# A fused attention and mixture-of-experts layer on one core: where the last batch's shared FFN result lives, and how expert weights, x1 rows and final tiles are buffered

**Profiler page.** One profiled execution on the slowest core, in us unless ns is written; L12 is line 12 of the kernel. 1 busy time (PEld: TensorE's weight loads), 2 busy tenths in 40 slices (PEclk: granted clock), 3 DMA queues, 4 the chain that ended last, 5 costly groups with the idle time before them and its releaser, 6 DMA issues.

```text
span 2573.5 us, 30181 instructions
## 1 busy us (share of the span) xinstructions
PE 1955.8 (76%) x11666; PEld 778.1 (30%) x11666; DVE 2020.1 (78%) x2892; ACT 1958.1 (76%) x1277; POOL 454.5 (18%) x331
## 2 busy tenths in 40 slices
PE   7789888887688888866988887688888766887600
PEld 4433233332122322211322322123223244666500
DVE  4497887888989899999889899999889864334265
ACT  2498998888999999999999999999999710112221
POOL 1010100101400000042010001400000012347731
PEclk9899999899899999989999999999999966988955
DMA  6325243334120212212020213122110127458877
GB/s 210 125 70 203 70 168 115 129 131 146 38 79 27 78 47 79 94 52 99 13 84 27 92 30 117 40 80 74 37 54 17 45 68 182 115 139 208 182 227 238
DMA packets 181959, 259.26 MB, mean 101 GB/s; under 512 B 22200, under 2 KB 162104, under 8 KB 173624
## 3 DMA queue, kind: packets, MB, share of 16 engines
q1 hardware_dynamic: 167328, 237.83, 27.9%
q0 software_dynamic: 12288, 18.88, 4.1%
q10 hardware_dynamic: 2200, 0.60, 0.1%
HBM read 187.25 MB, written 70.03 MB: 100 GB/s over the span
## 4 chain that ended last, share of the span: by engine, by line
ACT 34%; PE 30%; DVE 18%; DMA 7%; issue 6%; POOL 4%; SPq 1%; DVEq 0%; POOLq 0%; ACTq 0%
ACT TB L1001 31%; PE ps L827 10%; DVE TB L1310 7%; PE ps L733 5%; PE ps L771 4%; PE ps L778 4%; DVE TB L1334 4%; DMA out<-TB 2%; DVE st L1049 1%; DVE TB L1308 1%; DMA y_rows<-ZB 1%; PE ps L799 1%; PE ps L881 1%; POOL rs L1464 1%; POOL ve L1462 1%
## 5 line engine op out<-in xcount | busy, mean ns | idle before, releaser
L1001 ACT ACTIVATE TB<-ZB,nzk 128x2048 f32<-128x2048 f32 x937 | 1792.5, 1992 | 137.4 <-PE ps L827 91.0
L827 PE MATMUL ps<-TB,V 128*32 128x512 f32 x8192 | 1091.4, 630 | 311.3 <-DVE TB L1310 295.8
L1310 DVE TENSOR_SCALAR TB<-TB 128x2048 f32<-128x2048 f32 x937 | 1135.6, 1234 | 130.3 <-ACT TB L1001 126.4
L827 PEld LDWEIGHTS ps<-TB,V 128*32 128x32 f32 x8192 | 203.8, 111 | 1036.2 <-DVE TB L1310 673.4
L1462 POOL TENSOR_SCALAR ve<-mv 128x4 f32<-128x4 f32 x64 | 81.8, 1278 | 1249.7 <-DVE mv L1053 1249.7
L771 PE MATMUL ps<-XF,wsgu 128*128 128x512 f32 x512 | 258.9, 635 | 8.6 <-ACT XF L959 5.6
L1334 DVE SCALAR_TENSOR_TENSOR TB<-ZB,kz 128x2048 f32<-128x2048 f32 x87 | 215.0, 2471 | 5.2 <-PE ps L827 5.2
L1028 ACT ACTIVATE ZB<-ps 128x128 f32<-128x128 f32 x64 | 17.7, 277 | 205.4 <-PE ps L920 205.4
L771 PEld LDWEIGHTS ps<-XF,wsgu 128*128 128x128 f32 x512 | 93.0, 198 | 161.3 <-issue 141.4
L1308 DVE TENSOR_SCALAR TB<-TB,kz 128x2048 f32<-128x2048 f32 x87 | 122.9, 1413 | 0.0
L1464 POOL TENSOR_TENSOR rs<-ve,mhalf 128x4 f32<-128x4 f32 x64 | 112.3, 1755 | 5.3
(11 more groups left out here) (159 smaller groups left out, 1593.2 us busy)
## 6 DMA issues: line engine op xcount, KB each, us to landing
ZB<-zq_rows SPq DMA_DIRECT2D x64, 1024.0 KB, 7.3
scr<-fused_w SPq DMA_DIRECT2D x48, 512.0 KB, 3.5
TB<-in_egu_w SPq DMA_DIRECT2D x64, 256.0 KB, 3.4
TB<-y_rows SPq DMA_DIRECT2D x26, 512.0 KB, 5.0
fused_w<-TB SPq DMA_DIRECT2D x4, 2048.0 KB, 6.6
y_rows<-zero SPq DMA_DIRECT2D x16, 512.0 KB, 4.9
TB<-in_edn_w SPq DMA_DIRECT2D x64, 128.0 KB, 4.1
scr<-x_rows SPq DMA_DIRECT2D x14, 512.0 KB, 4.6
```

Source lines behind the costliest of these rows:

```text
L827: ins = pe.matmul(ps[c][32 * j:32 * j + 32, :], V[:, o:o + 32], tile(t)[:, 512 * c:512 * c + 512], start=(kb == 0), stop=(kb == KB - 1))
L1001: act.activation(tile(e), zrow(head), ACT.Abs, bias=nzk[b][:, kb * H + g:kb * H + g + 1], scale=1.0).then_inc(s_abs, 1)
L1310: dve.tensor_scalar(T, T, 1.0, 1.0, ALU.min, ALU.subtract).then_inc(s_bump, 1)
```

**Starting point.**

| what | number |
|---|---|
| median of three executions | 2580.52 us |
| the profiled execution's own time | 2574.84 us |
| its span in the trace | 2573.5 us |
| busy: PE, DVE, ACT, POOL | 1955.8, 2020.1, 1958.1, 454.5 us |
| `TB<-h_rows,ZB` gathers, GpSimd's queue | 64 of them |
| `y_rows<-ZB` scatters, GpSimd's queue | 64 of them |
| `TB<-in_egu_w` and `TB<-in_edn_w` loads | 64 each, 256 KB and 128 KB |

**Reference program.**

```python
# x: (4, 2048, 256); 64 experts, top 8, capacity 128; shared FFN width 512
x = x + layernorm(bump_attention(layernorm(x)))        # gives x1
def ffn(h):                                            # h = layernorm(x1), per batch of rows
    gu = h @ shared_gate_up_w
    shared = silu(gu[:, :Is]) * gu[:, Is:] @ shared_down_w
    shared = shared * sigmoid(h @ shared_gate_w)
    w, idx = top_k(softmax(h @ gate_w), 8)             # w is then divided by its sum
    slot = minimum(position of the token in its expert, 128)
    buf = zeros(E, 129, H).at[idx, slot].set(h)
    gu_e = einsum('ech,ehf->ecf', buf, expert_gate_up_w)
    out_e = einsum('eci,eih->ech', silu(gu_e[..., :I]) * gu_e[..., I:], expert_down_w)
    y = sum over the token's experts of out_e[idx, slot] * w    # dropped where the position is 128 or more
    return y + shared
x = x + layernorm(ffn(layernorm(x)))
```

**Patch.**

- The shared FFN result of the last batch stays in SBUF, in its own tile for each block (`y_of(b, k)`); its rows of `Y[0]` are set to zero in the first batch, and the final pass adds the tile to the last four groups on the VectorE.
- The 30 remaining units of the shared FFN go into every second expert step, one unit each, in place of two units a step from the first.
- Scatters alternate between the two copies from the first expert; before, the first 14 all went into `Y[1]`.
- Expert weights have 14 places instead of 6, and six experts are asked for early in the tail; nine x1 groups are loaded ahead of the x1 and h stores, in place of eight behind the routing's stores, and the other seven go into buffers of their own.
- The running counts are read back in five steps instead of one: 48 rows first, and four for each block of the last batch as it is stored.
- The final pass has 14 sets of tiles instead of 5, loads 9 groups ahead, and does not wait for a store before it loads until the 15th group.

```diff
@@ timetable: rows of Y set to zero in the first batch
-        sy += [(12 + 14 * i, "zero", i) for i in range(NTILE // 4)]
+        sy += [(12 + 12 * i, "zero", i) for i in range(NTILE // 4 + 4)]
...
 def shared_in_step(n):
     o = tail_shared()
-    return o[2 * (n + 1):2 * (n + 1) + 2]
+    return o[n // 2:n // 2 + 1] if n >= 0 and n % 2 == 0 else []
...
+        def y_of(b, k):
+            return view(T0, 1024 * k, [[256, 4], [1, 256]]) if b == last else view(S0, 1024, [[256, 4], [1, 256]])
...
         NX = 6
         AHEAD = NX - 2
+        wplace = [view(S0, 1040 + 768 * i, [[1, 768]]) for i in range(4)] + [view(T0, 14720 + 768 * i, [[1, 768]]) for i in range(2)]
+        wplace += [view(T0, 6144 + 768 * i, [[1, 768]]) for i in range(2)] + [view(T0, 8192 + 768 * i, [[1, 768]]) for i in range(6)]
+        NW = len(wplace)
...
         def chain_of(n):
-            return n % 2 if n >= 14 else 1
+            return n % 2
...
         NF = 5
         NG = NTILE // 4
+        NX1 = 9
+        NY = 14
+        AHEAD_Y = 9
...
         def sync_tail():
             b = last
             for k in range(4):
                 sync_stage("a", b, k)
-            for k in range(4):
-                sync_stage("x1", b, k)
-                sync_stage("h", b, k)
-            for k in range(4):
-                sync_stage("cum", b, k)
-                sync_stage("w2", b, k)
-            sync_stage("y", b, 0)
-            for k in range(4):
-                sp.wait_ge(q_cum[k], 64)
-            for h in range(2):
-                sp.dma_start(CS[64 * h:64 * h + 64], CUM[32 * h:32 * h + 32].rearrange("e i t -> i e t")).then_inc(q_cs, 16)
...
-            for n in range(AHEAD):
-                sync_expert(n)
-            for i in range(len(x1s)):
-                sp.dma_start(x1s[i], X1v[i]).then_inc(q_px, 16)
...
+            for n in range(6):
+                sync_expert(n)
...
+            for n in range(9):
+                sync_x1(n, q_px)
+            for k in range(4):
+                sync_stage("x1", b, k)
+                sync_stage("h", b, k)
+            for h in range(2):
+                sync_cum(h, 0, 48)
...
+            for k in range(5):
+                if k < 4:
+                    sync_stage("cum", b, k)
+                if k:
+                    sp.wait_ge(q_cum[k - 1], 64)
+                    for h in range(2):
+                        sync_cum(h, 44 + 4 * k, 48 + 4 * k)
...
+            for n in range(2, NE - NW + 2):
+                sync_expert(n + NW - 2)
...
+            for n in range(AHEAD_Y):
                 sync_load(n)
             for n in range(NG):
                 sp.wait_ge(s_fo, n + 1)
-                sp.dma_start(outv[n], yt[n % NF][0]).then_inc(q_o[n % NF], 16)
-                if n + NF < NG:
-                    sync_load(n + NF)
+                sp.dma_start(outv[n], yt[n % NY][0]).then_inc(q_o2 if n < NG - NY else q_o, 16)
+                if n + AHEAD_Y < NG:
+                    sync_load(n + AHEAD_Y)
...
         def sync_load(n):
-            else:
-                sp.wait_ge(q_o[s], 16 * (n // NF))
+            if n == NY:
+                sp.wait_ge(q_o2, 16 * (NG - NY))
             for c in range(2):
-                sp.dma_start(yt[s][c], Yv[c][n]).then_inc(q_f[s], 16)
-            if n >= len(x1s):
-                sp.dma_start(yt[s][2], X1v[n]).then_inc(q_f[s], 16)
+                sp.dma_start(yt[n % NY][c], Yv[c][n]).then_inc(q_f[n], 16)
+            if n >= NX1:
+                sync_x1(n, q_f[n])
...
         def vector_sum(n, v):
+            if n >= 12:
+                dve.tensor_tensor(t, t, y_of(last, n - 12), ALU.add).then_inc(s_fs, 1)
```

More of the change, by code:

```diff
@@ L407, in act_of @@
         def act_of(b):
-            return view(T0, 0, [[512, 4], [1, 512]]) if b == last else view(X0, 2048, [[512, 4], [1, 512]])
-        def y_of(b):
-            return view(T0, 2048, [[256, 4], [1, 256]]) if b == last else view(S0, 1024, [[256, 4], [1, 256]])
+            return view(T0, 4096, [[512, 4], [1, 512]]) if b == last else view(X0, 2048, [[512, 4], [1, 512]])
+        def y_of(b, k):
+            return view(T0, 1024 * k, [[256, 4], [1, 256]]) if b == last else view(S0, 1024, [[256, 4], [1, 256]])
         def routing(b, k):
@@ L470, in build @@
         AHEAD = NX - 2
-        q_ew = [sem(f"q_ew{i}") for i in range(NX)]
+        wplace = [view(S0, 1040 + 768 * i, [[1, 768]]) for i in range(4)] + [view(T0, 14720 + 768 * i, [[1, 768]]) for i in range(2)]
+        wplace += [view(T0, 6144 + 768 * i, [[1, 768]]) for i in range(2)] + [view(T0, 8192 + 768 * i, [[1, 768]]) for i in range(6)]
+        NW = len(wplace)
+        q_ew = [sem(f"q_ew{i}") for i in range(NW)]
         q_xe = [sem(f"q_xe{i}") for i in range(NX)]
@@ L478, in build @@
         WX = 8192
-        wgu = [view(W1, WX + 768 * i, [[256, 2], [1, 256]]) for i in range(NX)]
-        wdn = [view(W1, WX + 768 * i + 512, [[1, 256]]) for i in range(NX)]
+        wgu = [view(w, 0, [[256, 2], [1, 256]]) for w in wplace]
+        wdn = [view(w, 512, [[1, 256]]) for w in wplace]
         xe = [view(W1, WX + 4608 + 320 * i, [[1, 320]]) for i in range(NX)]
@@ L484, in build @@
         ae = [view(E0, 2048 + 128 * i, [[1, 128]]) for i in range(2)]
-        x1s = [view(ZB[:, 0:1], 1024 * i, [[256, 4], [1, 256]]) for i in range(8)]
+        x1s = [rows4(view(ZB[:, 0:1], 1024 * i, [[256, 4], [1, 256]])) for i in range(8)]
+        x1s += [[a[:, :] for a in nzk]]
+        x1s += [rows4(view(wsgu[:, 0, 0:1], 1024 * i, [[256, 4], [1, 256]])) for i in range(2)]
+        x1s += [rows4(view(wsdn[:, 0, 0:1], 0, [[256, 4], [1, 256]]))]
+        x1s += [rows4(view(E0, 1024 * i, [[256, 4], [1, 256]])) for i in range(4)]
         def chain_of(n):
-            return n % 2 if n >= 14 else 1
+            return n % 2
         def added_before(n):
@@ L497, in build @@
         NG = NTILE // 4
-        q_f = [sem(f"q_f{i}") for i in range(NF)]
-        q_o = [sem(f"q_o{i}") for i in range(NF)]
+        NX1 = 9
+        NY = 14
+        AHEAD_Y = 9
+        q_f = [sem(f"q_f{i}") for i in range(NG)]
+        q_o, q_o2 = sem("q_o"), sem("q_o2")
         s_fs, s_nm, s_fa, s_fo = sem("s_fs"), sem("s_nm"), sem("s_fa"), sem("s_fo")
-        yt = [[view(a_, o + 1024 * c, [[256, 4], [1, 256]]) for c in range(3)]
-              for a_, o in [(T0, 4096 * i) for i in range(4)] + [(S0, 0)]]
-        nm = [view(E0, 4 * i, [[1, 4]]) for i in range(NF)]
+        yt = [[view(a_, o + 1024 * c, [[256, 4], [1, 256]]) for c in range(2)]
+              for a_, o in [(T0, 2048 * i) for i in range(2, 8)] + [(a_, 2048 * i) for a_ in (S0, V[:, 0:1], ctxn[:, 0, 0:1], X0)
+                                                                 for i in range(2)]]
+        nm = [view(bw[:, 0, 0:1], 4 * i, [[1, 4]]) for i in range(NG)]
         def fetched(n):
-            s = n % NF
-            return 16 * sum(3 if i >= len(x1s) else 2 for i in range(s, n + 1, NF))
+            return 48 if n >= NX1 else 32
         def sync_program():
@@ L553, in sync_stage @@
             elif what == "zero":
-                sp.dma_start(Yv[1][b], view(zero[:, 0:1], 0, [[0, 4], [1, 256]])).then_inc(q_zy, 16)
+                rows = Yv[1][b] if b < NTILE // 4 else Yv[0][b - 4]
+                sp.dma_start(rows, view(zero[:, 0:1], 0, [[0, 4], [1, 256]])).then_inc(q_zy, 16)
             elif what == "x":
@@ L617, in sync_stage @@
                 sp.wait_ge(empty[kk], m + 1)
-                sp.dma_start(Yv[0][4 * b + k], y_of(b)).then_inc(q_y, 16)
+                sp.dma_start(Yv[0][4 * b + k], y_of(b, k)).then_inc(q_y, 16)
         def sync_expert(n):
-            s = n % NX
-            if n >= NX:
-                k, m = use["ed", n - NX]
+            s = n % NW
+            if n >= NW:
+                k, m = use["ed", n - NW]
                 sp.wait_ge(full[k], m + 1)
@@ L626, in sync_expert, with sync_x1, sync_cum @@
             sp.dma_start(wdn[s], edn_w[order[n]]).then_inc(q_ew[s], 16)
+        def sync_x1(n, done):
+            if n == 8:
+                for i in range(4):
+                    sp.dma_start(x1s[n][i], X1v[n][:, i, :]).then_inc(done, 16)
+            else:
+                r = x1s[n][0]
+                sp.dma_start(view(r, 0, [[256, 4], [1, 256]]), X1v[n]).then_inc(done, 16)
+        def sync_cum(h, i, j):
+            sp.dma_start(CS[64 * h + i:64 * h + j],
+                         CUM[32 * h:32 * h + 32, i:j].rearrange("e i t -> i e t")).then_inc(q_cs, 16)
         def sync_tail():
@@ L631, in sync_tail @@
                 sync_stage("a", b, k)
+            sp.wait_ge(q_y, 192)
+            for k in range(4):
+                sp.wait_ge(q_h[k], 48)
+                sp.wait_ge(q_w2[k], 48)
+                sp.wait_ge(q_cum[k], 48)
+            for n in range(6):
+                sync_expert(n)
+            for o in range(NB * H - 4, NB * H):
+                for w in row_used(o):
+                    sp.wait_ge(*w)
+            for n in range(9):
+                sync_x1(n, q_px)
```

(102 more changed lines are left out.)

**Estimate beforehand.** GpSimd, DMA and TensorE, all nearly full, were to bound the experts, and DMA the final pass. Gains of 45, 6 and 17 us off 2580.5 gave some 2513, put at 2516 us for the shared DMA; range 2486 to 2548.

**Effect.** Faster: a run takes 3.4% less time than it did.

The kernel after took 2490.78 us (median of four executions, 2489.66 to 2492.04 us), against 2580.08 us for the kernel before (four executions, 2575.98 to 2582.21 us). The ratio is 0.966, with a 95% interval of 0.964 to 0.968: 89 us faster. The profiled execution has a span of 2489.1 us, 84.4 us less than that of before.

The account below looks back on a forecast made before the run.

Parts of the forecast that it names:

- All three gains: In the tail: 45 us from the experts, 6 us from the head, 17 us from the final pass, 68 us together.
- Expert stage: Tail, from known slots to last scatter: spreading the shared units gives 3.6 us an expert, gain 45 us.
- Head: Tail, read of the counts: split, its last piece takes about half of 14.21 us, gain 6 us.
- Final pass: Tail, after the last scatter: 14 sets remove waits for 7 us stores, near 295 GB/s, gain 17 us.
- The way to the other side: Expert stage: early loads delay h stores, TensorE at half clock, all gains lost, about 2590 us; chance of slower 0.03.

**Why the time fell in the predicted range, and where the steps were off.**

The forecast was 2516 us, 64 us faster, with a range of 2486 to 2548 us. The kernel came out at 2490.78 us, 89 us faster, near the low end. All three gains were put too low: 68 us together, against 94 us between the two traces, of which an attention that ended 10 us later took back some. It was the width of the range that held the time, and not the sum. The main cause of the gain is the laying of the last batch's shared FFN units over the 64 expert steps, which pays because the shared result stays on chip and so leaves both copies of the sum open to scatters: with the units alone put back to the front, the changed kernel took 2536.76 us, 46 us more. The second cause is the final pass without waits for stores: with five sets of tiles in place of 14 it took 2516.04 us, 25 us more.

**Expert stage, predicted 45 us, measured 52 us in the two traces.** The step said that TensorE, full of shared units, starved GpSimd in the early steps, and that spread units would fill TensorE's later idle time. The traces bear it out: the 80 us from 2200 us on went from 20 gathers and scatters to 45, and TensorE is busy 39.1 and 38.9 of 40 us in the middle. I expected 3.6 us an expert from GpSimd, DMA and TensorE all being nearly full. By the busy times it was TensorE that was full: from 2200 to 2360 us it is busy 152.5 of 160 us and GpSimd 114.4, and the DMA share is 0.8, where it reaches 1.09 in the final pass; with 6 weight places in place of 14 the time stays at 2491.20 us. That TensorE alone sets the pace is read from the trace and was not tried. From the first scatter at 2174.2 us to the last at 2394.6 us it is 3.5 us an expert, where it was 4.2 us before (2184.6 to 2449.7 us). The Trainium skill ("Perfetto Trace Analysis", section "Optimization Strategy") says that where the most contended engine changes over time, interleaving the stretches may help; this case agrees, with 46 us for it in the changed kernel.

**What the prediction left out: the two copies and the shared result kept on chip.** The step put the whole gain of the expert stage down to the spreading. The kernel before with the units spread, and for that all scatters but the last in one copy, took 2618.52 us, 38 us slower than before. There a scatter into the copy that holds the shared result has to wait until all of that result is stored, near step 60, so that the rest queue on the other copy. Scatters into one copy follow each other at 4.6 to 5.0 us, and an expert step of the changed kernel takes 3.5 us. The Trainium skill ("DMA: Bandwidth & Descriptors", section "Rules for kernel authors") says that an accumulating DMA beside another access of the same bytes can lose a write, and to wait for the earlier one's semaphore. No run here shows a lost write; what the runs show is the price of the wait, 100.2 us of GpSimd's time in that kernel, against 3.4 us in the changed one with its two chains. What the shared result kept on chip is worth without the second chain was not tried. With only the first 14 scatters put back on one chain, the changed kernel took 2500.15 us, 9 us more.

**Head, predicted 6 us, measured 13 us.** The step said that the read of the counts, 14.21 us in one piece, would be split and its last piece take half of that. It took 4.59 us, but behind a store of the last counts of 4.64 us, which the old order hid: there the sync queue reached the read only 10 us after the last count, behind the wait for the routing weights and a store of the shared result. The new order brings the counts first, and from last count to landed read it is 11.3 us instead of 24.2. The step missed the queue's order. This is read from the two traces; it was not tried alone.

**Final pass, predicted 17 us, measured 29 us.** The mechanism was right: loads that wait for a store of some 7 us. With the sets cut to five it takes 118.6 us, with loads only five groups ahead but 14 sets it stays at 90.2 us. The size was off because I took 0.9 for the DMA share that could be reached, near 295 GB/s. The share went to 1.09, with 365 GB/s, nearly the same GB/s per share as before (335 against 330). So the transfers did not hold the pass at 295 GB/s; what then set the pace was VectorE, busy 39.4 of 40 us at 4.7 us a group and on the chain almost without a gap. The Trainium skill ("Perfetto Trace Analysis", section "Identifying the Most-Contended Engine") takes occupancy as a fair measure of how close VectorE is to its limit, and these 39.4 of 40 us agree. The sum had a slip too: the 27.5 MB it divided by GB/s were counted in units of 1024 times 1024 bytes, while the trace has 28.84 MB for the pass, so that its own working gives a gain of 13 to 14 us, half of the 29 us measured.

**The way to the other side did not come.** It said that the early loads would hold up the stores of h and slow the expert stage, with TensorE at half clock, so that all gains are lost. The early loads of weights and x1 did bring the DMA to 0.89 from 2060 to 2090 us, but from the end of the attention to the last count it is 71.2 us, against 71.5 before; and TensorE's granted clock was 0.87 to 0.96 of full from 2200 to 2360 us, not half. I had also taken 3 us off the sum because the three gains share one DMA; nothing in the runs asks for that.

**What to carry to other kernels.**

Where one engine is full in one stretch and idle in the next, lay its spare work over both, but look first for what the new order makes serial: here the order paid 46 us with two scatter chains and cost 38 us with one. Where a load waits for the store that frees its tile, give it more tiles, and ask which engine will be full then, as its busy time per group is the new floor. In a queue that issues in order, look at what stands ahead of the transfer on the chain, not only at the transfer's own length.

**What the runs showed of the hardware that I had not expected.**

The profile's mean DMA share can be above 1: 1.09 at 365 GB/s in the final pass, from transfers of 512 KB with some 1 KB a packet. A share of 1 is therefore not the limit, and how far a share below it is from the limit cannot be read from it. In the final pass a load of 512 KB took 8.7 us to land (median), against 5.0 us in the final pass of before, and the pass was still 29 us shorter, as more of them were under way at once: as an estimate, 365 GB/s for 8.7 us are six transfers of 512 KB, where 245 GB/s for the 5.0 us of a load and the 6.9 us of a store before are two to three.
